# Holding a routing scatter on Pool until VectorE's products of the shared network are made

**Profile.** The page is one execution under the profiler, slowest core; times in us unless marked ns, Lnnn a source line. Parts: engine busy times, 40 slices in busy tenths (PEclk is TensorE's granted clock), DMA queues, the critical chain, the costliest instruction groups (busy, mean ns, idle before and its releaser), DMA issues.

```text
span 684.9 us, 14802 instructions
## 1 busy us (share of the span) xinstructions
PE 620.6 (91%) x5300; PEld 510.5 (75%) x5300; DVE 486.4 (71%) x1555; ACT 418.9 (61%) x909; POOL 123.0 (18%) x245
## 2 busy tenths in 40 slices
PE   4899999999999999999999999999966996999930
PEld 2688888868888885888888588888854465999930
DVE  4788767688876768887676888766687632677746
ACT  4776656678655667766566876655643220677745
POOL 2000000000000000000000000000011576588840
PEclk9999999999999999999999999999987999899975
DMA  6600000050000005000000698000095111333243
GB/s 147 160 2 1 1 2 1 2 123 2 2 1 1 2 1 124 1 1 2 2 1 2 141 160 10 1 2 1 1 284 88 32 47 49 86 92 89 81 123 89
DMA packets 56392, 33.57 MB, mean 49 GB/s; under 512 B 23808, under 2 KB 49664, under 8 KB 56320
## 3 DMA queue, kind: packets, MB, share of 16 engines
q1 hardware_dynamic: 53760, 27.37, 20.3%
q0 software_dynamic: 2560, 5.26, 2.3%
HBM read 14.75 MB, written 9.48 MB: 35 GB/s over the span
## 4 chain that ended last, share of the span: by engine, by line
PE 64%; DVE 12%; POOL 11%; issue 6%; ACT 3%; DMA 2%; SPq 1%; POOLq 0%; ACTq 0%; DVEq 0%
PE ps_o L1080 19%; PE ps_t L967 18%; PE ps_s L1049 12%; PE ps_s L1051 9%; POOL y_rows L483 5%; POOL x_sorted L467 4%; PE ps_o L1090 4%; DVE k_l L673 3%; DVE q_hl L673 2%; POOL row_all L474 2%; PE ps_s L975 1%; DVE bn L708 1%; ACT k_h L502 1%; DVE rows L724 1%; PE ps_s L978 1%
## 5 line engine op out<-in xcount | busy, mean ns | idle before, releaser
L967 PE MATMUL ps_t<-ident,probs 128*128 128x128 f32 x1104 | 173.9, 275 | 11.7 <-ACT probs L514 11.6
L967 PEld LDWEIGHTS ps_t<-ident,probs 128*128 128x128 f32 x1104 | 135.3, 141 | 48.6 <-issue 11.6
L545 ACT ACTIVATE probs<-probs,nmax 128x128 f32<-128x128 f32 (+15 forms) x128 | 153.6, 1200 | 21.1 <-DVE nmax L768 12.3
L777 DVE COPY probsT<-ps_t 128x512 f32<-128x512 f32 (+3 forms) x160 | 91.2, 570 | 101.4 <-PE ps_t L967 100.4
L556 ACT ACTIVATE probsT<-ps_t 128x512 f32<-128x512 f32 (+3 forms) x160 | 89.7, 560 | 98.6 <-PE ps_t L967 97.4
L1049 PE MATMUL ps_s<-k_h,q_hl 128*128 128x512 f32 (+3 forms) x320 | 142.3, 448 | 0.5 <-DMA k_l<-k_l 0.5
L1080 PE MATMUL ps_o<-probsT,v_sb 128*64 128x128 f32 x2176 | 140.0, 277 | 1.3 <-DVE x_acc L792 1.2
L1080 PEld LDWEIGHTS ps_o<-probsT,v_sb 128*64 128x64 f32 x2176 | 116.8, 137 | 19.6 <-issue 14.6
L763 DVE TENSOR_SCALAR_CACHE_REDUCE probs<-ps_s 128x512 f32<-128x512 f32 x192 | 128.4, 686 | 0.7
L1051 PE MATMUL ps_s<-k_l,q_hl 128*128 128x512 f32 (+3 forms) x320 | 116.9, 366 | 0.0
L429 POOL TENSOR_TENSOR rden<-rsum,gate 128x2 f32<-128x2 f32 x64 | 12.5, 195 | 404.1 <-ACT probs L545 388.9
(11 more groups left out here) (144 smaller groups left out, 711.1 us busy)
## 6 DMA issues: line engine op xcount, KB each, us to landing
k_h<-k_h SPq DMA_DIRECT2D x32, 128.0 KB, 2.4
k_l<-k_l SPq DMA_DIRECT2D x32, 128.0 KB, 2.3
w_all<-in_L_ffn_W SPq DMA_DIRECT2D x2, 2048.0 KB, 11.3
xg<-x_sorted SPq DMA_DIRECT2D x48, 64.5 KB
x_sorted<-zeros SPq DMA_DIRECT2D x12, 256.0 KB, 9.6
act_s<-y_rows SPq DMA_DIRECT2D x8, 256.0 KB, 4.7
x_acc<-in_L_attn_tokens SPq DMA_DIRECT2D x4, 256.0 KB, 3.7
out<-x_acc SPq DMA_DIRECT2D x4, 256.0 KB, 2.3
```

Of the source, the lines that this page charges most:

```text
L545: nc.scalar.activation(probs[s % 2][h][:, 0:w], probs[s % 2][h][:, 0:w], ACT.Exp, bias=nmax[:, row], scale=-1.0, accum_out=rsum[:, row]).t ...
L777: nc.vector.tensor_copy(probsT[s % 2][h][:, c * BT:c * BT + w // P, :].rearrange("p n i -> p (n i)"), ps_t[1][:, 0:w]).then_inc(moved1, 1)
L967: return nc.tensor.transpose(dst, src, ident[:, :])
```

**Timings so far.**

| what | value |
|---|---|
| median of three runs | 687.03 us |
| the profiled execution's own time | 686.86 us |
| its span in the profile | 684.9 us |
| PE busy | 620.6 us (91%) |
| VectorE (DVE) busy | 486.4 us (71%) |
| ScalarE (ACT) busy | 418.9 us (61%) |
| Pool busy | 123.0 us (18%) |
| first and last start of the 32 scatters (line 467) | 535.9 and 578.6 us |
| products of the shared network (line 838), 16 | 530.7 to 569.3 us |
| chain that ended last | PE 64%, DVE 12%, Pool 11% of the span |
| of it the scatters into the table (line 467) | 4% of the span |

**Computes.**

```python
# x: the 2048 x 128 result of attention and the first layer norm
logits = xf @ Wg
_, topi = jax.lax.top_k(logits, 2)
gates = softmax(where(mask, logits, -inf))
for e in range(16):
    h = silu(xf @ W1[e] + b1[e]) * (xf @ W11[e] + b11[e])
    y = y + (h @ W2[e] + b2[e]) * gates[:, e, None]
z = (silu(xf @ Ws1 + bs1) * (xf @ Ws11 + bs11)) @ Ws2 + bs2     # the shared network, 512 wide
x = layernorm(xf + y + z)
```

**Change tried.** Ahead of the cast of tile t, Pool waits until the count of VectorE's products of the shared network has reached t + 3, and no more than 16. The cast, the two scatters, their order and everything on the other engines stay as they were.

```diff
             pool.wait_ge(rows_ready, NC)
             pool.wait_ge(slots_ready, 1)
             for t in range(NT):
+
+                pool.wait_ge(act_done, min(t + 3, NC * SB))
                 nc.gpsimd.tensor_copy(slot[:, :, t], slot_f[:, :, t]).then_inc(slot_noted, 1)
                 pool.wait_ge(slot_noted, t + 1)
                 for k in range(TOPK):
```

**Predicted.** It took Pool's chain of casts and 32 scatters, which opens the experts, as the bound: 687.03 + 2.5 for tile 0's wait - 0.6 won back = 688.9 us, range 687.7 to 689.7.

**Outcome.** The kernel needs nearly the same time, 0.43% more.

The changed kernel takes 690.42 us (median of 15 runs, 689.57 to 692.51), the kernel before 687.35 us in the same comparison (15 runs, 686.34 to 690.9). The ratio is 1.0043, with a 95% interval of 1.0029 to 1.0058: about 3 us slower, between 2.0 and 4.0 us. The forecast 688.9 us and its range up to 689.7 us were too low.

The account below looks back on a forecast made before the run.

Parts of the forecast that it names:

- bite once: Pool's cast of tile 0: waits for product 3, ending at 537.49, so starts about 2.5 us later; later tiles find products made.
- the delay would reach the end: Pool's chain of waits passes through all 32 scatters; the last one's landing opens the experts, which follow it.
- the term of 0.6 us: Pool's casts and scatters, started later: 0.6 us of the 2.5 us comes back, of a possible 1.2.
- The first tile's extra 0.5 us: Tile 0 on Pool took 3.21 us, 0.5 more than others, while VectorE did its gates; later it may take 2.7.
- tile 4's cast: On Pool, 0.87 us in place of 0.19 beside a VectorE operation from 546.32 to 547.25; shifted, it misses that.
- this danger: On Pool, the shifted scatters of tile 3 may now meet the VectorE operation that tile 4's cast misses; no size given.
- the sum: Whole kernel: 687.03 + 2.5 - 0.6 = 688.9 us.
- the experts simply following the last landing: After the last scatter: the experts follow its landing, with no further term for that stretch.
- the fifteen later waits: Pool's tiles after tile 0 follow at 2.70 us and find products made; tightest is tile 10, product 13 at 564.04.
- the shared network didn't move: Shared network beside Pool's chain: not the limit; its last sum ends at 577.45, before the last scatter has landed.
- VectorE's product 3 didn't come earlier: Rival: both collisions vanish, product 3 finishes a few tenths earlier, about 1.1 us remains, 688.1 us; chance within 0.2%: 0.31.

**Why the prediction was right in kind and wrong in size.**

The prediction said that the wait for products would bite once, on tile 0, for 2.5 us, and that the delay would reach the end because the 32 scatters open the experts. That held. The main cause of the longer time is Pool's wait on tile 0 for VectorE's third product. In the trace the first cast of slot numbers on Pool comes 2.66 us behind the end of the slot numbers on VectorE (0.16 us before), and the last scatter starts 46.07 us behind them (43.60 us before): 2.47 us later, of the 3.0 us (2.0 to 4.0) that the times show. With the hold on tile 0 alone the kernel was slower by the same ratio, 1.0041 against 1.0043; with all sixteen holds set one product lower, so that none bites, the ratio was 0.9994; and with product 3 moved ahead of the gates' weights on VectorE, the full hold cost 0.19 us in that stretch and not 2.47: the first cast came 0.65 us later than before, and 0.46 us came back in the scatters. (That kernel's time can't be told from the kernel before, though its trace still has 1.40 us more up to the end, where the full change has 3.01.)

The step that failed is the term of 0.6 us "back of a possible 1.2", the part of the wait that the 32 scatters were to win back by running faster once they started later. In the changed kernel 0.03 us came back: from first cast to last scatter it took 43.41 us, and 43.44 us before. The term had two parts.

- The first tile's extra 0.5 us was put down to VectorE, which was busy with the gates' weights at that time. In the changed kernel the gates are done before the first cast, and tile 0 takes 3.20 us still. In the six traces in which tile 1 itself didn't wait and the first scatter wasn't stretched further, it was 3.20 to 3.21 us: 0.59 us from cast to first scatter where 0.28 is usual, and 1.16 us for that scatter where 0.96 is usual. So the extra time goes with the first scatter, whether the gates' weights run beside it or not.
- The 0.67 us by which tile 4's cast was lengthened beside an operation of VectorE did go. But the shifted scatters of tile 3 met that operation and one took 1.38 us in place of 0.96, and a scatter at 580.60 us took 1.18 us beside VectorE's copy of the experts' weights. That is 0.67 us gained, and 0.42 and 0.22 us lost again. The prediction had named this danger and had still counted half of the possible return. A return of that size does exist at other shifts: with tile 0 alone held until the fifth product it was 0.65 us.

Without that term the sum would have been 687.03 + 2.5 = 689.5 us, inside the range but still 0.9 us under the median. Two smaller things make up the rest. The three runs that gave 687.03 us were at the low side: the kernel before had a median of 687.35 us over 15 runs, and of 688.5 us in two later lots, within a spread of 686.3 to 690.9 us. A range of 2 us left no room for it. And from the last scatter to the first result scatter the changed kernel took 10.98 us, 0.53 us more than before, for which the prediction, with the experts simply following the last landing, had no term. It lies on TensorE behind the first load: from TensorE's first transposes of table rows to that result scatter it is 6.77 us, and 6.19 us before. TensorE's granted clock was at 0.50 (1.2 GHz) from 583 to 590 us, after 8.55 us in which it had stood idle (6.10 us before), and its second expert's matmuls took 1.91 us (1.67 before). The timeline of TensorE has these rows in the kernel before:

```profile
582.83 0.44 PE L967 MATMUL ps_t<-ident,xg 128*128 128x128 f32 x1 [6.10 <-DMA xg<-x_sorted]
...
585.72 1.67 PE L1199 MATMUL ps_s<-xgT,w_now 128*128 128x128 f32 x8
```

and these in the changed kernel:

```profile
587.74 0.87 PE L969 MATMUL ps_t<-ident,xg 128*128 128x128 f32 x2 [8.55 <-DMA xg<-x_sorted]
...
590.64 1.91 PE L1201 MATMUL ps_s<-xgT,w_now 128*128 128x128 f32 x8
```

Together, 687.35 + 2.47 + 0.53 = 690.35 us, beside the 690.42 us measured. Whether the hold causes that 0.5 us stays open: with a filling of transposes in that gap the stretch was 10.29 us, but the filling ended too early to keep the clock up, the stretch varied by 0.5 us among the kernels in which tile 0 waits for no product, and in one of these, with all holds one product lower, the second expert's matmuls took 1.91 us too, after 6.15 us of idle time.

The prediction's rest held: the fifteen later waits found their products made, the shared network didn't move (its last sum ended 42.48 us behind the slot numbers before and 42.46 us behind them after), and VectorE's product 3 didn't come earlier.

**What to carry to other kernels.**

A wait that is set in front of a chain which opens the next stage costs, once, the distance to its latest event: here 2.5 us for the first of sixteen. Check each later wait against the chain as it would run without the first, since one early delay can hide later ones (here two waits of 0.17 and 0.65 us that showed only when the first hold was taken away). Count a collision as given back only if the shifted rows are laid against the other engine's timeline; here the shift removed a meeting that cost 0.67 us and made two others that cost 0.42 and 0.22 us.

**What the runs showed of the hardware.**

**The start of the kernel lies up to 3.3 us apart in the eight traces.** The timeline of TensorE has the first score matmul at this time in the kernel before:

```profile
32.34 0.30 PE L1049 MATMUL ps_s<-k_h,q_hl 128*128 128x128 f32 x1 [0.46 <-DMA k_l<-k_l]
```

and in the changed kernel, in its profiled execution:

```profile
34.91 0.31 PE L1051 MATMUL ps_s<-k_h,q_hl 128*128 128x128 f32 x1
```

In the eight traces it lies between 32.16 and 35.46 us, while the way from there to the end of the slot numbers is 502.55 to 502.69 us in all of them. The three kernels in which tile 0 waits for no product have the three earliest starts (32.16 to 32.34 us), but each trace is one pass. The spans of the timed runs speak against an effect of the change: they go from 684.6 to 687.9 us in the two later lots of the kernel before and from 687.8 to 690.5 us with the full change, so either kernel varies by about 3 us, and the traced passes were near the low end of the one and the high end of the other. The lowest spans lie 3.2 us apart and the highest 2.6 us; a start that the change had moved by a further 2.5 us would have put them over 5 us apart. Busy time in stretches (us, busy of PE, PEld, DVE, ACT, POOL, then the granted clock of PE, the DMA share and GB/s) shows the clock in that time: 1.00 is 2.4 GHz, and 0.65 to 0.67 is a mean between that and the lower level, 1.2 GHz (0.50). The kernel before:

```profile
20.00:25.00 5.00, 4.69 (x16) 2.90 (x16) 3.40 (x5) 4.40 (x8) 0.00 (x0) 0.66 0.74 167
25.00:30.00 5.00, 5.00 (x34) 3.96 (x34) 4.85 (x9) 4.20 (x7) 0.00 (x0) 1.00 0.75 168
30.00:35.00 5.00, 4.45 (x30) 3.59 (x29) 2.69 (x12) 4.08 (x13) 0.71 (x3) 1.00 0.25 56
```

and the changed kernel:

```profile
20.00:25.00 5.00, 4.19 (x25) 2.90 (x23) 3.15 (x5) 4.86 (x10) 0.00 (x0) 1.00 0.71 158
25.00:30.00 5.00, 4.59 (x14) 3.08 (x15) 4.87 (x8) 3.34 (x6) 0.00 (x0) 0.65 0.75 166
30.00:35.00 5.00, 5.00 (x33) 5.00 (x33) 1.14 (x3) 2.76 (x5) 0.00 (x0) 0.67 0.33 70
```

The clock falls at another place of the first projections each time, and two stretches are below 1.00 in the second, one in the first. That is not the whole of it: the kernel with tile 0 held to product 5 had the same mean clock from 20 to 36 us as the kernel before (0.89), and its first score came 1.81 us later. What sets the start was not tried. The Trainium skill, "TensorE: Matmul & The Clock Gate", section "What's actually happening", says that the moment at which the clock rises varies from run to run; the traces agree, though of two kernels: the mean is back at 1.00 from 25 us on in the one, and still at 0.67 from 30 to 35 us in the other.

**A cast on Pool that meets a certain VectorE operation on two operands in memory ends just behind it.** The operation is a comparison of 768 elements on one partition, and in the five traces in which a cast overlaps it the cast ended 0.04 to 0.05 us behind it. In the kernel before, the cast at 546.43 us ended at 547.30 us, 0.05 us behind that operation's end at 547.25 us. In the kernel with tile 0 held to product 5, the operation and Pool met like this; the timeline of VectorE (start us, duration us, what) first:

```profile
548.09 0.94 DVE L896 TENSOR_TENSOR past<-it,tiles_end 1x768 f32<-1x768 f32 x1
```

and the timeline of Pool:

```profile
547.91 0.96 POOL L470 DMA_INDIRECT x_sorted<-rows,slot  x1 [0.31 <-issue]
...
548.87 0.20 POOL L467 CAST slot<-slot_f 128x2 uint32<-128x2 f32 x1
```

A scatter already under way kept its 0.96 us, and the cast that came at the operation's end lost nothing. In the changed kernel the scatter that started at 549.20 us, inside the operation from 548.79 to 549.74 us, took 1.38 us, and so did the scatter that met it in the kernel with the hold on tile 0 alone. Not every scatter beside such work is lengthened: in the kernel before the first one started at 535.91 us, while VectorE multiplied two operands in memory for the gates (535.58 to 536.37 us), and took 1.16 us, as it did in the changed kernel with no such product beside it. The Trainium skill, "SBUF — State Buffer", section "Who interferes with whom", states that a VectorE instruction with two inputs in this memory contends with an instruction of GpSimd that reads it; the lengthened casts agree. The same section infers that such an instruction leaves the making of a DMA's descriptors alone; the 1.38 us of an indirect scatter, 0.42 us over the usual, seem to differ from that here, and the measurement decides. Whether what waits there is the making of the descriptors or the scatter's reading of its offsets was not tried.
